# Cross-attention and mixture-of-experts kernel: sums moved on chip, keys and queries read in longer rows, the shared expert's pieces first in the last units, the first batches' projections in earlier units

**Trace summary.** How to read it: one execution, slowest core, us unless ns; L and a number is a source line. 1 busy time by engine, 2 the same in 40 slices (tenths; PEclk the granted TensorE clock), 3 DMA queues, 4 the chain that set the end, 5 groups by cost and what they waited for, 6 DMA issues and landing times.

```text
span 920.1 us, 24071 instructions
## 1 busy us (share of the span) xinstructions
PE 811.7 (88%) x8812; PEld 527.0 (57%) x8812; DVE 584.7 (64%) x1256; ACT 399.6 (43%) x659; POOL 377.2 (41%) x551
## 2 busy tenths in 40 slices
PE   3668889888888899987989687999999999999996
PEld 2434445555455455543455454777777777756554
DVE  6666567777787788776657776444444444447887
ACT  3125545545555555564634322343444344443331
POOL 5322425567865556664411141011111111146774
PEclk9779899999899999999999998999999999999999
DMA  9443434445444544435320212222222222223643
GB/s 292 115 131 122 123 107 134 131 144 151 123 140 114 143 132 132 138 96 145 89 66 23 81 59 86 65 81 81 81 82 82 81 80 78 93 93 104 209 139 103
DMA packets 100885, 102.85 MB, mean 112 GB/s; under 512 B 16483, under 2 KB 85219, under 8 KB 100773
## 3 DMA queue, kind: packets, MB, share of 16 engines
q1 hardware_dynamic: 82980, 66.67, 24.8%
q0 software_dynamic: 9552, 26.10, 8.7%
q10 hardware_dynamic: 8240, 8.56, 3.2%
HBM read 62.61 MB, written 38.40 MB: 110 GB/s over the span
## 4 chain that ended last, share of the span: by engine, by line
PE 53%; DVE 16%; DMA 9%; ACT 7%; issue 6%; SPq 4%; POOL 3%; ACTq 2%; DVEq 0%; POOLq 0%
PE ps_st L1709 14%; PE ps_m L1733 8%; PE ps_st L986 4%; DMA den_scratch<-sums 4%; PE ps_o L1035 4%; PE ps_st L1332 4%; PE ps_m L1092 4%; SPq L504 4%; PE ps_m L1059 3%; ACT p L707 2%; ACTq L381 2%; DVE qk L1576 2%; PE ps_o L1691 2%; DVE mx L867 2%; DVE xr L1588 2%
## 5 line engine op out<-in xcount | busy, mean ns | idle before, releaser
L867 DVE TENSOR_REDUCE mx<-ps_st 128x4 f32<-128x1024 f32 x128 | 155.5, 1216 | 46.4 <-PE ps_st L1003 39.2
L707 ACT ACTIVATE p<-ps_st 128x1024 f32<-128x1024 f32 x128 | 130.9, 1023 | 85.2 <-PE ps_st L1019 78.9
L1709 PE MATMUL ps_st<-fwh,p 128*128 x568 | 138.7, 313 | 2.2 <-DVE p L1609 2.2
L1438 POOL DMA_DIRECT2D sorted_out<-p x71 | 38.4, 541 | 220.6 <-ACT p L1488 216.4
L1709 PE MATMUL ps_st<-fwl,p 128*128 x284 | 88.8, 313 | 0.0
L986 PE MATMUL ps_st<-maskq,identb 64*64 64x512 bf16 x512 | 54.8, 419 | 34.1 <-DMA qk<-qk_scratch 20.4
L1264 POOL DMA_INDIRECT expert_rows<-hrow,slot x64 | 67.6, 1056 | 33.6 <-DVE slot L1255 16.9
L986 PE MATMUL ps_st<-mb_k,identb 64*64 64x512 bf16 x256 | 52.9, 410 | 26.0 <-ACT p L707 25.9
L1709 PEld LDWEIGHTS ps_st<-fwh,p 128*128 128x128 f16 x568 | 55.6, 98 | 28.8 <-issue 2.7
L611 POOL TENSOR_TENSOR o<-o,rb 128x256 f32<-128x256 f32 x56 | 40.3, 752 | 63.0 <-DMA rb<-den_scratch 63.0
L1446 POOL DMA_INDIRECT p<-sorted_out,xn x52 | 53.6, 1031 | 24.0 <-issue 12.8
(11 more groups left out here) (238 smaller groups left out, 2014.9 us busy)
## 6 DMA issues: line engine op xcount, KB each, us to landing
arena<-ffn_dram SPq DMA_DIRECT2D x20, 544.0 KB, 3.9
p<-expert_rows SPq DMA_DIRECT2D x71, 128.0 KB, 2.1
sorted_out<-p POOLq DMA_DIRECT2D x71, 128.0 KB, 2.0
qk<-qk_scratch SPq DMA_DIRECT2D x132, 64.0 KB, 2.6
qk_scratch<-arena SPq DMA_DIRECT2D x32, 256.0 KB
xr<-x_dram SPq DMA_DIRECT2D x8, 512.0 KB, 7.4
arena<-ctx_dram SPq DMA_DIRECT2D x16, 256.0 KB, 2.8
hT_dram<-hT ACTq DMA_DIRECT2D x16, 256.0 KB, 3.5
```

Of the source, the lines that this page charges most:

```text
L707: eng.activation(expo[n % 4][:, :, :], ps_st[pair["T", n]][:, :].rearrange("p (h q) -> p h q", h=4), ACT.Exp, scale=SCALE).then_inc(s_e, 1)
L867: eng.tensor_reduce(mx[b % 2][:, qt, :].rearrange("p (h g j) -> p h g j", h=2, g=HG)[:, :, hg, :], ps_st[pair["S", 8 * b + n]][:, :].rearr ...
L1709: last = mm(o[:, 0:INTER], xgT[k % 2][:, xl, dc, :], (fwh, fwl)[wl][:, bass.ds(e, 1), w0 + dc * INTER:w0 + (dc + 1) * INTER], start=dc == ...
```

**Timings so far.**

- time, median of 3 runs (lowest to highest): 920.2 us (918.51 to 920.87)
- the profiled execution: its own time, its span: 921.95 us, 920.1 us
- busy over the span: PE, DVE, ACT, POOL: 88%, 64%, 43%, 41%
- mean granted TensorE clock: 0.97 of full speed
- PE busy in 0 to 30, 30 to 60, 60 to 100 us: 10.1, 20.1, 32.0 us
- DMA share, rate in 0 to 30 us: 0.84, 258 GB/s
- PE busy in 500 to 520, 520 to 540, 540 to 600 us: 15.5, 14.7, 50.1 us
- DVE busy in the same three: 16.1, 13.8, 35.8 us
- PE busy in 600 to 850 us: 249.0 us
- DMA packets, those under 2 KB: 100,885, 85,219
- `qk<-qk_scratch` from issue to landing, median: 2.6 us for 64 KB

**Task.**

```python
def reference(x, ctx, mask, Wq, Wk, Wv, Wo, biases, ffn weights):   # x, ctx: 16 x 256 x 256
    ...
    q, k, v = layernorm(x) @ Wq_w + Wq_b, ctx @ Wk_w + Wk_b, ctx @ Wv_w + Wv_b    # 16 heads of 16
    scores = jnp.einsum('bhqd,bhkd->bhqk', q, k) / jnp.sqrt(jnp.float32(DK))
    scores = jnp.where(mask == 0, jnp.float32(-1000000000.0), scores)
    attn = jax.nn.softmax(scores, axis=-1)
    x = x + jnp.einsum('bhqk,bhkd->bhqd', attn, v) @ Wo_w + Wo_b
    h = layernorm(x)
    scores = jax.nn.softmax(h @ gate_w.T)                 # 8 experts, the best 2 of each row
    out = sum over the 2 experts of w * (silu(h @ gate.T) * (h @ up.T)) @ down.T   # width 352
    shared = silu(h @ shared_gate_w.T) * (h @ shared_up_w.T) @ shared_down_w.T     # width 704
    return x + out + sigmoid(h @ shared_expert_gate_w.T) * shared
```

**Change tried.** Four parts. The sums go from `o32` straight to `sums`, SBUF to SBUF, in one transfer. The columns of the projection weights are reordered and the scratch laid out so that the 8 heads of one row are 4 KB in one piece; each batch is read in 8 transfers where it was 12. In the units after the last transposed scores, a shared piece comes ahead of the batch's own work on TensorE, ScalarE and VectorE, and its gate is one Silu on ScalarE with one product on VectorE where it was Tanh and two. Batches 1 and 2 are projected in earlier units, the mask is prepared behind the first transposes, and `x` is loaded in pieces over the first iterations. With these: the normalised output is written over `rb` and not `o32`, batch 14 of it goes to GpSimd, and GpSimd's scatter and weight splits change their order.

```diff
-        qhl = spans["qhl"].rearrange("p (l h t) -> p l h t", l=2, h=2)
-        khl = spans["khl"].rearrange("p (l h t) -> p l h t", l=2, h=2)
+        qhl = spans["qhl"].rearrange("p (h l t) -> p h l t", l=2, h=2)
+        khl = spans["khl"].rearrange("p (h l t) -> p h l t", l=2, h=2)
...
-        order = ["mask", "any"]
+        order = []
...
-        LATE = 2
+        LATE, AWAY = 1, 2
         LAG_S, LAG_T, LAG_V = 8, 20, 21
...
-                ("o", 14): 149, ("hn", 14): 150, ("rh", 14): 151, ("lo", 14): 152, ("ht", 14): 153, ("tw", 14): 154,
+                ("o", 14): 150, ("hn", 14): 151, ("rh", 14): 151, ("lo", 14): 152, ("ht", 14): 153, ("tw", 14): 154,
                 ("rt", 14): 154, ("ex", 14): 155, ("route", 14): 156,
...
         when = {(kind, b): 8 * (b + lag[kind]) + slots[kind] for kind in slots for b in range(NB)}
         when.update(tail)
+        when.update({("nrm", b): 8 * b - 2 for b in range(3, NB)})
+        when.update({("stats", b): 8 * b - 13 for b in range(2, NB)})
+        when.update({("stats", 1): 1, ("nrm", 1): 3, ("xt", 1): 5, ("ct", 1): 6, ("q", 1): 7, ("k", 1): 7, ("v", 1): 10,
+                     ("nrm", 2): 12, ("xt", 2): 14, ("ct", 2): 15, ("q", 2): 16, ("k", 2): 17, ("v", 2): 18})
...
         for i in range(ITER):
             for u in range(8):
                 order += uses(i, u)
+                if (i, u) == (0, 2):
+                    order += ["mask", "any"]
...
-            usual = [(b, g - 8 * b) for b in range(max(0, g // 8 - 1), min(late, g // 8 + 1)) if 0 <= g - 8 * b <= 7]
+            usual = [(b, g - 8 * b) for b in range(max(0, g // 8 - 1), min(late, g // 8 + 1)) if 0 <= g - 8 * b <= 8]
             return usual + [(late, step) for n, step in enumerate((0, 1, 2, 3, 4, 6, 7)) if g == 8 * late + n]
 
-        def sums_out(eng, b):
+        def sums_across(eng, b):
             eng.wait_ge(s_oc, b + 1)
-            eng.dma_start(den_scratch[b, 0, :].rearrange("(j c) -> j c", j=4), o32[DK:P:32, :]).then_inc(s_dw, 16)
-
-        def sums_in(eng, b):
-            eng.wait_ge(s_dw, 16 * (b + 1))
             if b:
                 eng.wait_ge(s_rw, 16 * b)
-            eng.dma_start(den[:, :], den_scratch[b, 0, :].rearrange("(p c) -> p c", p=P)).then_inc(s_dr, 16)
+            eng.dma_start(den[:, :], o32[DK:P:32, :].rearrange("j (k c) -> j k c", k=32)).then_inc(s_dr, 16)
 
         def shares_out(eng, b):
             eng.wait_ge(s_rc, b + 1)
...
-            for n in range(1, 8):
+
+            def load_x(n):
                 eng.dma_start(xr[:, 4 * n:4 * n + 4, :], xv[:, 4 * n:4 * n + 4, :]).then_inc(s_x[n], 16)
+
+            load_x(1)
...
                     for what, hl, s_lo, s_w in ((0, qhl, s_ql, s_qw), (1, khl, s_kl, s_kw)):
                         eng.wait_ge(s_lo, i + 1)
-                        eng.dma_start(qk_scratch[i, what, :, :, :, :].rearrange("l h r t -> r l h t"),
+                        eng.dma_start(qk_scratch[i, what, :, :, :, :].rearrange("h l r t -> r h l t"),
                                       hl[:, :, :, :]).then_inc(s_w, 16)
                     if i == 0:
                         eng.wait_ge(s_const, 8)
                     if i >= 3:
                         eng.wait_ge(s_st, 8 * (i - 2))
-                    for what, dst, s_w, parts in ((0, qs[i % 3], s_qw, (0, 0, 1)), (1, ks[i % 3], s_kw, (0, 1, 0))):
+                    for what, dst, s_w, twice in ((0, qs[i % 3], s_qw, (0, DK)), (1, ks[i % 3], s_kw, (2 * DK, 0))):
                         eng.wait_ge(s_w, 16 * (i + 1))
+                        single, both = twice
                         for hh in range(2):
-                            for n, part in enumerate(parts):
-                                row = 64 * hh + 16 * n
-                                src = qk_scratch[i, what, part, hh, :, :].rearrange("(p d) t -> d p t", d=DK)
-                                eng.dma_start(dst[row:row + DK, :, :], src).then_inc(s_qk[i % 3], 16)
+                            row = 64 * hh
+                            src = qk_scratch[i, what, hh, :, :, :].rearrange("l (d p) t -> (l d) p t", d=DK)
+                            eng.dma_start(dst[row + both:row + both + 2 * DK, :, :], src).then_inc(s_qk[i % 3], 16)
+                            eng.dma_start(dst[row + single:row + single + DK, :, :], src[0:DK, :, :]).then_inc(s_qk[i % 3], 16)
+                if 1 <= i < 7:
+                    load_x(i + 1)
+                if i == 1:
+                    for j in due[i][0]:
+                        load_half(j)
                 for j in due[i][1]:
                     load_half(j)
                 if i == NB:
...
-                b = i - 4
-                if 0 <= b < NB - LATE:
...
-                for part in due[i]:
-                    for j in part:
-                        split_half(j)
+                b = i - 4
+                if 0 <= b < NB - LATE:
+
+                    eng.wait_ge(s_rr, 64 * (b + 1))
+                    eng.wait_ge(s_oc, b + 1)
+                    for g in range(HG):
+                        cols = slice(g * SEQ, (g + 1) * SEQ)
+                        last = eng.tensor_tensor(rb[:, cols], o32[:, cols], rb[:, cols], ALU.mult)
+                    last.then_inc(s_n, 1)
+                for j in due[i][0]:
+                    high_half(j)
+                if 0 <= b < NB - LATE:
+
+                    eng.wait_ge(s_onh, b + 1)
+                    for g in range(HG):
+                        last = eng.tensor_tensor(onl[:, g, :], rb[:, g * SEQ:(g + 1) * SEQ], onh[:, g, :], ALU.subtract)
+                    last.then_inc(s_onl, 1)
+                for j in due[i][0]:
+                    low_half(j)
+                for j in due[i][1]:
+                    high_half(j)
+                    low_half(j)
...
+                    if k >= paired:
+                        rows = slice(P - TAIL, P) if merged(n, c) else slice(0, P)
+                        eng.activation(gs[k % 2][rows, :], ps_g[side(k)][0:TAIL if merged(n, c) else P, :],
+                                       ACT.Silu).then_inc(moe.f_si, 1)
+                    elif merged(n, c):
+                        eng.wait_ge(moe.f_hl, k - 1)
+                        eng.activation(gs[k % 2][P - TAIL:, :], ps_g[side(k)][0:TAIL, :], ACT.Tanh, scale=0.5)
+                        eng.activation(hf[k % 2][P - TAIL:, :], ps_g[side(k)][0:TAIL, :], ACT.Copy).then_inc(moe.f_si, 1)
+                    else:
+                        eng.activation(gs[k % 2][:, :], ps_g[side(k)][:, :], ACT.Tanh, scale=0.5).then_inc(moe.f_si, 1)
+
...
-            eng.activation(bhl[0:1, :], b32[0:1, :], ACT.Copy).then_inc(s_bh, 1)
             eng.activation(bh2[32:33, :], b32[32:33, :], ACT.Copy).then_inc(s_bh, 1)
-            eng.wait_ge(s_id, 16)
-            eng.activation(identb[:, :], ident[:, :], ACT.Copy).then_inc(s_idb, 1)
-            eng.activation(identh[:, :], ident[:, :], ACT.Copy).then_inc(s_idb, 1)
-            eng.wait_ge(s_mbT, 1)
-            eng.activation(mb_k[:, :, :], bank("mask")[:, :].rearrange("p (t q) -> p t q", t=TT), ACT.Copy).then_inc(s_mbk, 1)
-            eng.wait_ge(s_anyb, 1)
-            eng.activation(anyr[:, :], bank("any")[:, 0:SEQ], ACT.Copy).then_inc(s_any33, 1)
-            eng.wait_ge(s_mbk, 1)
-            eng.wait_ge(s_any33, 1)
-            eng.nop().then_inc(s_free[0], 1)
-            eng.nop().then_inc(s_free[1], 1)
             for i in range(ITER):
                 for u in range(8):
+                    first = 8 * i + u > LAST_T + 1
+                    if first:
+                        shared_activation(i, u)
...
                     for b, step in dividing(i, u):
-                        if step == 0 and b < NB - LATE:
-                            sums_out(eng, b)
-                        elif step == 1 and b < NB - LATE:
-                            sums_in(eng, b)
-                        elif step == 3 and b < NB - LATE:
+                        if step == 0 and b < NB - AWAY:
+                            sums_across(eng, b)
+                        elif step == 3 and b < NB - AWAY:
                             shares_out(eng, b)
-                        elif step == 4 and b < NB - LATE:
+                        elif step == 5 and b < NB - AWAY:
                             shares_in(eng, b)
-                        elif step == (6 if b < NB - LATE else 7):
+                        elif step == (8 if b < NB - 2 else 6 if b < NB - LATE else 7):
                             eng.wait_ge(s_n, b + 1)
                             if b:
                                 eng.wait_ge(s_o, b)
-                            eng.activation(onh[:, :, :], o32[:, :].rearrange("p (g t) -> p g t", g=HG),
+                            eng.activation(onh[:, :, :], rb[:, :].rearrange("p (g t) -> p g t", g=HG),
                                            ACT.Copy).then_inc(s_onh, 1)
...
+                    rows = slice(P - TAIL, P) if merged(n, c) else slice(0, P)
```

(168 more changed lines are left out.)

162 lines of the change are left out of this document (50 added, 112 removed).

**Effect.** The kernel now needs 3.3% less time.

With the change the kernel takes 889.14 us (median of 10 runs, 885.02 to 894.21) where the kernel before took 918.75 us (10 runs, 916.09 to 924.1): a ratio of 0.9673, 95% interval 0.9646 to 0.9701. The profiled execution took 887.74 us, with a span of 885.9 us.

What follows compares the result with a forecast made beforehand. The prediction took TensorE to set the pace, held up most at the two ends of attention. 920 less 12, 3 and 5 gave about 900 us, with 8 in 10 between 887 and 913.

Steps and rivals of the forecast that it cites:

- 12 us at the start: First 110 us: 14 us saved on TensorE's waits for reads and mask, less 2 for work that only moves.
- 3 us in the steady part: Steady part of attention: 3 of TensorE's 32.3 us of waits for exponentials and maxima go.
- 5 us in the last units: Last batches: pieces ahead of the chain cover TensorE's 12.0 us of waits; about half, 5 us, is gained.
- bound by its own work: Steady part: limited by TensorE's own work and a tight cycle with ScalarE and VectorE; 3 us gained.
- The danger that the forecast named: Every batch: GpSimd's new order delays the output; with other delays and the start's gain lost, 926 us.
- The sums themselves lie off the path: Steady part: moving the sums gains nothing itself; one ScalarE transfer fewer and earlier GpSimd buffers give 3 us.
- 1 or 2 us with two other savings: Start: fewer issues, longer rows and x loads put off bring the first scores another 1 or 2 us forward.
- the mask's wait: Start: of TensorE's 11.4 us for the mask about 3 are saved, since normalised rows still need VectorE.
- the forecast let 11 us go: Start: batch 0's journey through DRAM stays; the next two, some 11 of 19.8 us of waits, should go.
- 11, 3 and 1 or 2 us: Start: savings on reads, mask, and issues with longer rows and later x loads, put together as 14 us.
- The cost that the forecast feared: Last batches: pieces placed first hold back batches 14 and 15, ScalarE changing between Exp and Silu; part of 926 us.
- The experts' tiles after 600 us are untouched: After 600 us, where TensorE is nearly always busy: the change leaves the experts' tiles as they were.

**Why the prediction was right in its range and wrong about the steady part.**

The kernel was forecast to fall from 920 to 900 us, between 887 and 913 us; it fell from 918.75 to 889.14 us (885.02 to 894.21), a ratio of 0.9673 (0.9646 to 0.9701). The direction held, and the range held with 2 us to spare; the gain was 30 us and not 20. Of the three terms, 12 us at the start, 3 us in the steady part and 5 us in the last units, only the first is near what its stretch gained.

- **The main cause is the steady part, and in it the place of two ScalarE instructions together with GpSimd's order.** The forecast called this part bound by its own work and gave it 3 us. That is the step that failed. Between the inversions of the sums of batch 0 and batch 13 the kernel went from 345.9 to 319.4 us; the trace of another kernel with the old steps, as fast as the one before (ratio 0.9997), has 336.9 us there, so the gain is 17 to 27 of the 34.2 us by which the profiled spans differ. Before, between 110 and 440 us, ScalarE stood 26.7 us at the issue of the reads that bring the inverted sums (the shares) back, since their write to DRAM had not landed: it takes 3.8 us (median), and the reads came one unit, about 3.3 us, behind it. It stood another 22.4 us for GpSimd's product of output and shares, ahead of its copy of that product's high half. Copies that TensorE needed were behind both. With the reads one unit later, the high half two units later, the product written over `rb` and GpSimd reordered, and nothing else, the kernel took 902.74 us against 919.8 us, ratio 0.9815 (0.9778 to 0.9851), over half of the whole gain, and of the waits at these two places 2.2 us were left; 7.7 us for the product remained ahead of another copy. How much each of the two waits cost was not measured apart.
- **Neither the later units nor GpSimd's order does it without the other.** With only the two unit numbers put back, the otherwise changed kernel took 929.75 us against 919.41 us before, ratio 1.0134 (1.0073 to 1.0194), and ScalarE waited 50.7 us for the product. With the kernel before given the later units but GpSimd left in its old order it was 929.45 us, ratio 1.0126 (1.0067 to 1.0185), and GpSimd waited 62.8 us for the high half. The danger that the forecast named, that GpSimd's new order delays the output in every batch (926 us, with the start's gain lost as well), is thus real; the later units are what removes it.
- **"The sums themselves lie off the path" was right of the transfer and wrong of what surrounds it.** The one on-chip transfer alone measured 915.36 against 915.5 us, ratio 0.9997 (0.9976 to 1.0019). But the way of the shares back through DRAM was on the path: the page before has `DMA den_scratch<-sums` with 4% of the whole chain, about 37 us of 920.1. The forecast went by the list of TensorE's waits, which names first the exponentials and the maxima in this part.
- **The longer rows were sized as a small help at the start, 1 or 2 us with two other savings; they brought 0.8%.** With the keys and queries alone read in 8 transfers of 4 KB rows the kernel took 907.99 against 915.5 us, ratio 0.9918 (0.9887 to 0.9948). By the traces batch 0's sums come 3.0 us earlier, and most of the rest falls in the steady part (331.6 us from batch 0 to 13, for 345.9 and 336.9 in the two traces without the rows). Why it pays there is argued, not shown: SyncE issues four transfers fewer per batch, and the packets under 2 KB fall from 85,219 to 59,619.
- **The start was forecast at 12 us. In the whole change batch 0's sums do come 10.5 us earlier, but the start's edits alone brought no time.** Of its pieces, the mask's wait fell as forecast, from 11.4 to 8.4 us; the waits for the reads fell from 19.8 to 1.0 us, where the forecast let 11 us go. It also added short: 11, 3 and 1 or 2 us are 15 or 16 and not 14. With the first batches projected earlier, the mask later and `x` in pieces, and nothing else, the kernel took 919.56 against 915.5 us, ratio 1.0033 (1.0008 to 1.0057). What the forecast took for granted is that removed waits are time gained. Here TensorE's waits for the reads and the mask (31.2 us) gave way to 8.6 us for the normalised rows, 7.7 us for the maxima, 6.2 us that were left for the reads, and others; batch 0's lead was 2.0 us, and it was gone by batch 3. ScalarE stood 34.5 us in the steady part at the issue of the reads of the shares, so that this wait ate the lead is likely, but argued. Beside the later steps and the longer rows the same edits brought batch 0's sums 6.2 us forward (89.6 to 83.4 us) and the kernel some 4 us (ratio 0.9735 to 0.9687, intervals that overlap; spans 892.5 to 887.0 us).
- **The last units were forecast at 5 us; they brought about 1 us, which is within the noise.** With the whole change but this part the kernel took 891.0 us, ratio 0.9687 (0.9648 to 0.9726), against 0.9673 with it. The forecast took half of 12.0 us of TensorE's waits; they fell by 2.3 us. From batch 13's sums to the last slots it was 114.8 us without the part and 114.0 us with it. The cost that the forecast feared, ScalarE changing between Exp and Silu, is there: seven table loads of 1.28 us in 440 to 570 us, where there was one with Tanh. Whether they are what eats the gain stays open.
- **"The experts' tiles after 600 us are untouched" held**: from the last slots to the end it was 370.1 us before and 369.2 us after.

That the range held was in part luck. By stretches the forecast was 12, 3 and 5 us; the traces show 10.5 us up to batch 0's sums, 17 to 27 us from there to batch 13's, and nothing or a small loss in the last batches. The largest gain came from edits for which the forecast had no term.

**What to carry to other kernels.**

Read the waits of every engine that takes work in order, not only of the busiest one. A wait at the issue of a DMA that needs another DMA's landing shows as "issue" ahead of an innocent instruction, and as a DMA in the chain; put that issue as many steps later as the landing takes. A step moved later on one engine can become a wait on the engine that consumes it, so look at both orders together. Here the later steps with GpSimd in its old order cost 1.3%, the new order without the later steps left an otherwise improved kernel 1.3% slower than before, and both together gained 1.9%. And a lead won at the start counts only as far as the stretch behind it does not wait for something else: the same edits brought nothing alone and some 4 us once the steady part was freed.

**What the runs showed of the hardware.**

In 100 to 400 us, the same 300 us of both kernels, the views by window show (stretch, length, busy us and instructions of TensorE, its weight loads, VectorE, ScalarE and GpSimd, then the granted clock, the DMA share and GB/s), before and after:

```profile
100.00:400.00 300.00, 270.45 (x4007) 159.31 (x4003) 227.17 (x481) 165.69 (x232) 184.05 (x294) 0.96 0.44 127
```

```profile
100.00:400.00 300.00, 274.32 (x4286) 166.93 (x4286) 248.20 (x521) 177.78 (x248) 196.69 (x314) 1.00 0.51 144
```

TensorE does 7% more matmuls (4286 for 4007) in 1.4% more busy time. The granted clock was 0.96 in the kernel with the stalls and 1.00 in the other, 1.00 being the level of 2.4 GHz; over the whole kernel TensorE's busy time falls from 811.7 to 801.8 us with the same 8812 instructions. The Trainium skill has it in "Perfetto Trace Analysis", section "Matmul Optimizations", that the engine "dynamically scales power based on utilization"; these two traces agree, in that the clock is the higher where TensorE waits less. The agreement is not general: with the two step numbers put back in the changed kernel, TensorE is busy for less of the same 300 us than in either (257.70 us) and its mean granted clock is 0.98. Some 10 us of busy time, nearly a third of the gain, went with the removed stalls (799.9 us busy with the later steps and GpSimd's order alone, 818.3 us with the start's edits alone); which of the two leads to the other no run here separates.

A read of 128 KB in 4 KB rows took 3.0 us from issue to landing (median of `qk<-qk_scratch` after), one of 64 KB in 512-byte pieces 2.6 us before: twice the bytes for 15% more time. But the changed kernel's reads of 64 KB in 4 KB rows also took 3.0 us (median of 44), so a single read did not get faster by its longer rows; what fell is the number of reads and of packets.
